# A six-layer local-attention network on eight cores: the norm's root moved from VectorE to ScalarE and GpSimd, the second block arranged by whole layers

## What was changed

The root for q and k goes to other engines: GpSimd puts a floor under the 32 sums, ScalarE takes the logarithm and then the exponential of minus half of it, and GpSimd refines that guess by one Newton step in four operations. Layer norm's root is one power on GpSimd, apart from the first. All lists are ordered anew, and the tiles of the stages shift: in block 0, q and k of a tile are projected and partly transposed in the same step. In block 1 a step is a whole layer: one list has all operations of its four tiles, interleaved with the start or the end of the neighbouring layer, and each tile of the four has its own PSUM banks. The ring of split weights holds 12 chunks instead of 10, two layers' worth. The rope tables of all tiles, loaded once before, are loaded by DMA tile by tile in block 0, into a ring of four. The zeros ahead of the first tile are written once at the start. ScalarE's tables (one for logarithm, exponential, copy and square, one for gelu) are loaded by explicit instructions.

The diff, cut to its core; the lists of block 1 are cut after their start.

```diff
--- before.py
+++ after.py
-ROOTS = 2 * HEADS + 1
+ROOTS = 2 * HEADS
...
-W_RING = 10
+W_RING = 12
+TRIG_RING = 4
...
-        trig_sb = sb("trig_sb", [P, 4, TILES, DH])
+        trig_sb = sb("trig_sb", [P, TRIG_RING, 4, DH])
...
-        STAGES = (5, 5)
-        LAYER_STEPS = (5, 5)
-        NORM_ROOT, LN_ROOT = (1, 1), (3, 3)
-        PV_FIRST = (1, 1)
-        X_LAST_USE = (v_done[0], v_done[0])
-        SPLIT_LAG = (1, 1)
-        OWN_AT = [{0: (4,), 1: (5,)}, {0: (4, 5)}]
-        CHUNKS_AT = [{6 + k: (k,) for k in range(W_RING - W_CHUNKS)},
-                     {2 + k: (2 * k, 2 * k + 1) for k in range((W_RING - W_CHUNKS) // 2)}]
+        STAGES = 5
+        LAYER_STAGES = 3
+        SPLIT_LAG = 1
+        CHUNKS_AT = {4 + k: (k,) for k in range(W_CHUNKS)}
+        PART_CHUNKS = [(0, 1), (2, 3), (4,), (5,)]
...
-        BANKS = [Banks(qk=[0, 4, 5, 2], v=[4, 4], q=[0, 7], k=[7, 3], s=[2, 3],
...
+        BANKS = [[Banks(qk=[1, 5, 4, 3], v=[0, 4], q=[6, 7], k=[6, 6], s=[5, 7], p=[1, 2],
+                        o=[2, 0], y=2, mean=5, var=4, spread=6, gate=6, up=1, down=1)],
+                 [Banks(qk=[2, 4, 0, 2], v=[4, 1], q=[2, 4], k=[5, 0], s=[2, 5], p=[0, 1],
+                        o=[6, 4], y=4, mean=7, var=0, spread=0, gate=0, up=3, down=3),
...
+        X_LAST_USE = [[v_done[0]], [v_done[0], v_done[1], v_done[0], v_done[0]]]
...
+            nothing = [None] * QT
+            layers = [[now.get(t) for t in range(TILES - QT, TILES)] for now in of_layer[DEPTH:]]
+            by_layer = [tuple(layers[s - k] if 0 <= s - k < DEPTH else nothing for k in range(LAYER_STAGES))
+                        for s in range(DEPTH + LAYER_STAGES - 1)]
+            return (by_tile, by_layer), turns, [a for now in of_layer for a in now.values()]
...
+        def w_part(ring, L, k):
+            return ring[:, (L * W_CHUNKS + k) % W_RING, :]
 
         def weights_to_split(blk, s):
-            L, j = TURNS[blk][s] if s >= 0 and TURNS[blk][s] else (2 * DEPTH, None)
-            own = [(L, k) for k in OWN_AT[blk].get(j, ())] if L > 0 else []
-            return own + ([(L + 1, k) for k in CHUNKS_AT[blk].get(j, ())] if L + 1 < 2 * DEPTH else [])
+            if blk == 0:
+                L, j = TURNS[s] if 0 <= s < len(TURNS) else (2 * DEPTH, None)
+                return [(L + 1, k) for k in CHUNKS_AT.get(j, ())] if L + 1 < 2 * DEPTH else []
+            L = DEPTH + s // 4
+            return [(L + 1, k) for k in PART_CHUNKS[s % 4]] if L + 1 < 2 * DEPTH else []
...
             def full_step(at):
+                run(at[1], project_qk, 1)
+                run(at[3], transpose_p, 1)
                 run(at[1], project_qk, 3)
+                run(at[1], project_qk, 2)
+                run(at[2], transpose_k, 0)
+                run(at[3], transpose_p, 0)
+                run(at[2], scores, 1)
+                run(at[3], p_times_v, 1)
                 run(at[4], spread)
-                run(at[3], p_times_v, 1)
-                run(at[2], transpose_q, 1)
-                run(at[2], transpose_k, 1)
+                run(at[2], scores, 0)
                 run(at[3], p_times_v, 0)
-                run(at[2], transpose_k, 0)
-                run(at[2], transpose_q, 0)
-                run(at[0], project_qk, 1)
-                run(at[2], scores, 1)
-                run(at[2], scores, 0)
-                run(at[0], project_qk, 0)
-                run(at[3], project_out)
                 run(at[4], ffn_gate)
-                run(at[3], mean)
                 run(at[4], ffn_up)
                 run(at[2], project_v, 1)
-                run(at[3], variance)
-                run(at[2], transpose_p, 1)
+                run(at[3], project_out)
+                run(at[1], transpose_q, 1)
+                run(at[1], transpose_q, 0)
                 run(at[4], ffn_down)
                 run(at[2], project_v, 0)
-                run(at[0], project_qk, 2)
-                run(at[2], transpose_p, 0)
...
+            def layer_step(at):
+                run(at[2][1], scores, 1)
+                run(at[2][0], transpose_p, 0)
+                run(at[2][0], p_times_v, 1)
+                run(at[2][1], project_v, 0)
+                run(at[2][0], p_times_v, 0)
+                run(at[2][3], project_qk, 1)
+                run(at[2][3], project_qk, 2)
+                run(at[2][3], project_qk, 0)
...
+            def log_sums(a):
+                use_tables("natural_log_exp_and_others")
+                done(act, floor_done, a)
+                before(act, guess_done, a)
+                nc.scalar.activation(root_t[:, :], root_s[:, :], ACT.Ln).then_inc(log_done, 1)
+
+            def first_guess(a):
+                use_tables("natural_log_exp_and_others")
+                done(act, log_done, a)
+                before(act, root_done, a)
+                nc.scalar.activation(guess[:, :], root_t[:, :], ACT.Exp, scale=-0.5).then_inc(guess_done, 1)
+
...
             def full_step(at):
-                run(at[3], place_p, 0)
-                run(at[1], squares, 3)
-                run(at[1], squares, 2)
-                run(at[2], place_q, 1)
-                run(at[2], halo)
+                run(at[3], place_v, 1)
+                run(at[4], ln_squares)
                 run(at[2], place_k, 1)
-                run(at[2], place_k, 0)
-                run(at[2], place_q, 0)
-                run(at[0], squares, 1)
-                run(at[3], place_o)
-                run(at[2], exponentials, 1)
-                run(at[2], exponentials, 0)
-                run(at[0], squares, 0)
-                run(at[4], gelu)
-                run(at[3], ln_squares)
-                run(at[2], place_v, 1)
-                run(at[2], place_v, 0)
-                run(at[2], place_p, 1)
-
-            def short_step(at):
+                run(at[1], squares, 0)
+                run(at[3], place_v, 0)
                 run(at[1], squares, 1)
-                run(at[3], place_p, 1)
-                run(at[1], squares, 0)
-                run(at[3], place_p, 0)
                 run(at[2], place_q, 1)
                 run(at[1], squares, 3)
-                run(at[2], place_k, 1)
+                run(at[3], place_p, 1)
+                run(at[2], place_k, 0)
+                run(at[1], squares, 2)
+                run(at[3], place_p, 0)
+                run(at[1], log_sums)
+                run(at[1], first_guess)
+                run(at[1], halo)
+                run(at[2], exponentials, 1)
                 run(at[3], place_o)
-                run(at[1], squares, 2)
-                run(at[2], place_q, 0)
-                run(at[2], place_k, 0)
...
-            def root(norm, ln, k):
-                if norm is None and ln is None:
-                    return
-                if k == 0:
-                    if norm is not None:
-                        for i in range(4):
-                            done(dve, ssq_done[i], norm)
-                    if ln is not None:
-                        done(dve, eps_done, ln)
-                if k == 2:
-                    if norm is not None:
-                        for i in range(4):
-                            before(dve, norm_done[i], norm)
-                    if ln is not None:
-                        before(dve, spread_done, ln)
-                cols = slice(0 if norm is not None else ROOTS - 1, ROOTS if ln is not None else ROOTS - 1)
-                base = ((norm.norm_root if norm is not None else ln.ln_root)) * ROOT_STEPS + 1
-                root_step(dve, root_done, k, sums[:, cols], 1e-24, ALU.max, inv[:, cols], base).then_inc(root_done, 1)
 
...
             def full_step(s, at):
-                run(at[3], zero_v_halo)
+                run(at[1], sine, 0)
+                run(at[1], sum_squares, 1)
+                run(at[1], sum_squares, 0)
                 run(at[1], sum_squares, 3)
+                run(at[1], cosine, 1)
+                run(at[1], sine, 1)
+                run(at[2], row_max, 1)
+                run(at[1], sum_squares, 2)
+                run(at[2], less_max, 1)
+                run(at[4], over_deviation)
+                run(at[1], cosine, 3)
                 run(at[1], sine, 2)
+                run(at[1], cosine, 2)
+                run(at[2], row_max, 0)
+                run(at[2], less_max, 0)
+                weights(s, 0)
+                run(at[1], sine, 3)
+                run(at[4], hidden)
+                run(at[2], sum_of_exp, 1)
+                run(at[3], add_attention)
+                run(at[2], inverse_sum, 1)
                 run(at[0], round_x)
                 if s == 0:
                     dve_norm_scale(dve, 0, range(1, CHUNKS))
-                weights(s, 0)
-                run(at[4], over_deviation)
-                run(at[1], cosine, 2)
-                run(at[1], cosine, 3)
-                run(at[1], sum_squares, 2)
-                run(at[0], sine, 1)
-                run(at[2], row_max, 1)
-                run(at[2], less_max, 1)
-                run(at[2], row_max, 0)
```

(170 more changed lines are left out.)

649 lines of the change are left out of this document (463 added, 186 removed).

## The computation

```python
# x: 2048 tokens of 128 channels. ffn_net: 6 layers, 16 heads of 64, windows of 32 tokens.
def attn_layer(x, Wqkv, qs, ksc, Wo):
    q, k, v = split(x @ Wqkv)                     # each of 16 heads x 64
    q = q / max(norm(q), 1e-12) * qs              # a root for each head and token
    k = k / max(norm(k), 1e-12) * ksc
    q = q * cos * scale + rotate_half(q) * sin * scale
    k = k * cos / scale + rotate_half(k) * sin / scale
    return local_attention(q, k, v) @ Wo          # a window looks at itself and the one before
def ffn_layer(x, g, bln, W1, b1, W2, b2):
    xn = (x - mean(x)) / sqrt(var(x) + 1e-5) * g + bln      # layer norm's root
    a, gate = split(xn @ W1 + b1)
    return a * gelu(gate) @ W2 + b2
def ffn_net(x):
    for i in range(6):
        x = attn_layer(shift_tokens(x), ...) + x
        x = ffn_layer(shift_tokens(x), ...) + x
    return x
x = x + 0.5 * ffn_net(layernorm(x))               # "block 0" in the kernel
x = x + causal_attention(layernorm(x)) @ Wproj
x = x + 0.5 * ffn_net(layernorm(x))               # "block 1"
```

## Where the time went without the edit

| | before |
|---|---|
| median of 3 runs | 2547.99 us |
| the profiled execution | 2544.48 us, span 2542.6 us |
| spans of the cores | 2533.2 to 2542.6 us |
| PE busy | 2272.1 us (89%) |
| DVE busy | 2136.7 us (84%) |
| ACT busy | 1791.9 us (70%) |
| POOL busy | 1530.8 us (60%) |
| mean granted clock of TensorE, slowest core | 0.961 |

### Profiler output for the unedited kernel

The page is one execution under the profiler, slowest core; times in us unless marked ns, Lnnn a source line. Parts: engine busy times, 40 slices in busy tenths (PEclk is TensorE's granted clock), DMA queues, the critical chain, the costliest instruction groups (busy, mean ns, idle before and its releaser), DMA issues. The chain is left out here.

```text
span 2542.6 us, 72760 instructions; the slowest of 8 cores (2533.2 to 2542.6 us)
## 1 busy us (share of the span) xinstructions
PE 2272.1 (89%) x25237; PEld 1792.3 (70%) x25237; DVE 2136.7 (84%) x5611; ACT 1791.9 (70%) x3201; POOL 1530.8 (60%) x1483
## 2 busy tenths in 40 slices
PE   5999989999899998999989999899997888887777
PEld 4777767777777777777777777777774567675666
DVE  7799998999889998898989999899973398878876
ACT  2678877878777887788778888787873256674544
POOL 4566665766666666676656766666650086666553
PEclk8899999999999999999999999999997899998988
DMA  5011011111111111110111011111110011211100
GB/s 157 27 33 29 27 55 43 29 29 31 51 44 30 30 29 49 46 32 27 30 52 45 27 33 29 50 43 33 29 28 26 1 49 46 62 50 59 54 19 26
DMA packets 56090, 101.03 MB, mean 40 GB/s; under 512 B 8394, under 2 KB 25938, under 8 KB 54067
## 3 DMA queue, kind: packets, MB, share of 16 engines
q1 hardware_dynamic: 55732, 96.37, 12.9%
HBM read 36.45 MB, written 0.13 MB: 14 GB/s over the span
## 5 line engine op out<-in xcount | busy, mean ns | idle before, releaser
L974 POOL TENSOR_TENSOR qk<-qk,inv 128x512 f32<-128x512 f32 x468 | 474.0, 1045 | 246.6 <-DVE inv L682 246.6
L968 POOL TENSOR_TENSOR qk<-raw,scratch 128x512 f32<-128x512 f32 x468 | 588.8, 1280 | 34.5 <-PE bank L339 26.2
L980 POOL TENSOR_TENSOR scratch<-scratch,rinv 128x512 f32<-128x512 f32 x234 | 244.5, 1046 | 430.0 <-DVE rinv L780 422.8
L731 DVE TENSOR_TENSOR scratch<-bank,tab 128x256 f32<-128x256 f32 x936 | 351.1, 416 | 126.4 <-ACT scratch L527 77.0
L327 PE MATMUL bank<-w_hi,x_hi 128*128 128x512 f32 x702 | 331.6, 472 | 43.5 <-POOL x_lo L960 34.1
L527 ACT ACTIVATE scratch<-bank 128x512 f32<-128x512 f32 x468 | 277.3, 595 | 132.0 <-DVE sums L739 93.1
L534 ACT ACTIVATE qz<-bank 64x512 f32<-64x512 f32 x468 | 275.4, 588 | 73.8 <-PE bank L339 71.1
L339 PE MATMUL bank<-identf,qk 128*128 128x128 f32 x1872 | 289.9, 291 | 31.7 <-POOL qk L974 16.2
L721 DVE TENSOR_TENSOR raw<-bank,tab 128x512 f32<-128x512 f32 x468 | 311.0, 680 | 6.3 <-ACT scratch L527 3.2
L739 DVE TENSOR_REDUCE sums<-scratch 128x8 f32<-128x512 f32 x468 | 305.5, 673 | 0.0
L395 PE MATMUL bank<-pT,v_area 128*64 128x64 f32 x7488 | 281.0, 230 | 26.3 <-issue 25.0
(11 more groups left out here) (120 smaller groups left out, 4122.9 us busy)
## 6 DMA issues: line engine op xcount, KB each, us to landing
v_area<-v_area SPq DMA_DIRECT2D x234, 192.0 KB, 2.4
wraw<-w_qkv_dram SPq DMA_DIRECT2D x12, 1536.0 KB, 8.2
v_area<-v_area SPq DMA_DIRECT2D x105, 128.0 KB, 2.3
wo<-w_o_dram SPq DMA_DIRECT2D x12, 512.0 KB, 5.6
w<-w_dram SPq DMA_DIRECT2D x12, 341.0 KB
trig_sb<-trig_dram SPq DMA_DIRECT2D x1, 1536.0 KB, 19.5
w<-w_dram SPq DMA_DIRECT2D x12, 128.0 KB
xm<-x_t_dram SPq DMA_DIRECT2D x1, 1024.0 KB, 5.2
```

Of the source, the lines that this page charges most:

```text
L731: last = nc.vector.tensor_tensor(heads(sinp[:, i, :])[:, :, o * half:(o + 1) * half], heads(banks[bank_of.qk[i]][:, :])[:, :, (1 - o) * ha ...
L968: nc.gpsimd.tensor_tensor(qk[:, i, :], cosp[:, i, :], sinp[:, i, :], ALU.add).then_inc(rope_done[i], 1)
L974: nc.gpsimd.tensor_tensor(heads(qk[:, i, :]), heads(qk[:, i, :]), per_head(rnorm[:, i, :]), ALU.mult).then_inc(norm_done[i], 1)
```

## On the chip

The edit saved 8.5% of the run time.

The kernel after takes 2342.32 us, the median of 4 runs (2341.0 to 2343.17 us); the kernel before takes 2547.99 us, the median of three. The ratio of after to before, compared on the same chip, is 0.915, with a 95% interval of 0.9054 to 0.9246.

The account below looks back on a forecast made before the run. The prediction took TensorE to set block 0's step, with VectorE also nearly full, and block 1 to have gaps. From 2548 us it took 100 us for block 0 and 45 for block 1: 2403 us, range 2310 to 2495.

Parts of the forecast that it names:

- VectorE was nearly full and held TensorE back: Block 0: VectorE 89 to 91% busy, TensorE's remaining 6% mostly waits for it, 33.4 us for xA and 32.0 for xB.
- The sizes of the moved work: Block 0, per step: VectorE loses about 2.7 us, ScalarE gains 0.4 us, GpSimd gains 1.3 us.
- TensorE sets the step: its own work, 18.3 us, and a residual wait of 0.2 us: Block 0: a step falls to 18.5 us, 1.0 us less over 98 steps, about 100 us gained.
- Block 1, I take 45 us: Block 1: order by whole layers, without the empty step at each layer's end, fills 45 of 115 us of gap.
- The rope tables by DMA: Block 0: some 95 loads of 128 KB, each four tiles ahead, on DMA engines 11 to 12% busy, cost nothing.
- The way to the other side: Root chained over three engines, q and k transposed when projected: 0.7 us wait in 117 steps, about 2630 us; slower, chance 0.06.

Follow-up runs that it names:

- idle root: Kernel after, plus the ten root steps repeated on VectorE on buffers nobody reads, real root left on GpSimd and ScalarE: 2716.77 us, ratio to before 1.0661.

## Review

### Why the prediction was right, and where it was mis-sized

The forecast was 2403 us with a range of 2310 to 2495 us, and faster by over 2% with a chance of 0.86. The kernel takes 2342.32 us, within the range, 206 us less than the 2547.99 us before, where the sum had 145 us.

**The main cause.** The gain comes from two parts that are worth something only together: the root of q and k leaves VectorE, and the lists of all engines are in an order that lets TensorE use the time. With the root alone moved to GpSimd and ScalarE in the old order, the kernel took 2543.08 us, the same as before. With the new order alone and the root back on VectorE, it took 2570.55 us, 1% more than before. With both it takes 2342.32 us, a ratio of 0.915 (0.9054 to 0.9246). The order behind the first of these figures is mine, with the new operations put into the old lists at two sets of places; a better one may exist. The same holds for the second figure, where the places of the ten steps in the new lists are mine. So the runs show that the two parts were needed together here, not that no old order could use the move, nor that no new one could carry the old root. What in the new order does it was not taken apart.

What each part does is seen on TensorE in block 0. The new order, with the root still on VectorE, brought TensorE's busy time of a tile from 18.3 to 16.7 us, but the time in which it stood idle rose from 1.2 to 2.5 us. Moving the root inside the new order left the busy time at 16.6 us and took the idle time down to 0.9 us.

**VectorE was nearly full and held TensorE back: right in the new order, in part in the old.** The prediction took TensorE's waits for VectorE as the mark, put all of block 0's gain down to VectorE's freed time, and had no term for the new order there. With the root alone moved in the old order VectorE was relieved by 2.8 us a tile (17.4 to 14.6), yet block 0 ended only 39 us earlier, and block 1 lost 37 us. With four idle sums added to VectorE in the kernel after (2.7 us a tile, nothing else touched), it took 2509.88 us, 167.6 us more. With seven of the root's ten steps left out in the old order, at no price on other engines, it took 2444.29 us, 104 us less than before; that shortened the chain of the root too.

**The sizes of the moved work: nearly right.** VectorE's busy time fell by 2.3 us a tile in block 0 (17.4 to 15.1), where 2.7 us were forecast. The missing 0.4 us are the cast that writes x_hi, which grew from 270 to 709 ns beside a busier GpSimd. GpSimd's rose by 204.2 us over 117 tiles, 1.7 us each, against an estimate of 1.3 us: layer norm's power alone takes 570 ns on a single column. ScalarE's rose by 34.4 us, 0.3 us a tile, against 0.4 us. ScalarE is now 88% busy in block 0 and VectorE 86%; GpSimd, with 83%, and ScalarE appear in TensorE's waits there with 7.8 us each, so neither holds it back much.

**"TensorE sets the step: its own work, 18.3 us, and a residual wait of 0.2 us": this is the step that failed.** The 18.3 us were TensorE's busy time of a tile, taken as its work. The same matmuls kept it busy 16.6 us a tile after the change, with 0.9 us of idle time instead of 0.2 us, and a step takes 17.5 us, not 18.5. So block 0 gave 169 us and not 100 us. The busy time was no floor, it went with the order of the lists: 16.7 us with the root back on VectorE and 16.6 us with the four idle sums, though steps took 19.2 and 18.9 us there. Why matmuls in the old order are busy for longer the runs do not show. The weight loads of a tile took 14.5 us before and after. The Trainium skill, in Perfetto Trace Analysis, section "Identifying the Most-Contended Engine", says that the matmul busy share is no good measure of the distance to the limit, and takes the busy share of LDWEIGHTS, the weight loads, beside the achieved FLOPs. The traces agree: the share of the weight loads was 74.5% from 200 to 1600 us before and is 82.7% after, while the busy share of matmuls went from 94.0 to 94.8% in a kernel whose steps are 10% shorter.

**The range was met partly by luck.** The sum gave block 0 100 us for VectorE's freed time alone; with the root alone moved, block 0 gained 39 us. And it left out what the new order did to TensorE's time of a tile. The two errors went opposite ways. What is left of them, 69 us in block 0, and 8 us the other way in block 1, fitted into the range.

**"Block 1, I take 45 us": right in kind and near in size.** From its first x_lo to the end it went from 516.6 to 479.8 us, 37 us. It too needs both parts: with the root alone moved it lasted 553.5 us, with the new order alone 533.0 us. The arrangement by layers was not run apart from the rest of the order.

**The rope tables by DMA, forecast at nothing:** all 96 loads landed in 2.4 us (median), and TensorE's list of waits in block 0 names none of them. They were not undone alone.

**The way to the other side,** the chain over three engines with each link queued in order: it did not come in the kernel after, but it is real. In the first placement of the moved root in the old order, GpSimd stood 4.3 us a step ahead of layer norm's root and the kernel took 2893.74 us, 13% more than before, at a mean granted clock of 0.90 instead of 0.96. With layer norm's root later in the list it took 2543.08 us.

### What to carry to other kernels

When several engines are 80 to 95% busy and pass tiles to each other in fixed lists, as here, taking work off one of them and ordering the lists anew can belong together; the result of one alone did not tell what the pair gives. Do not take matmul busy time as a floor of the step: it was 16.6 to 18.3 us for the same tile, by the order of the lists, while the weight loads stayed at about 14.5 us in the kernels at full clock. When a small operation is moved into another engine's list, look first at what that engine then waits for: one wait of 4.3 us a step, and the lower clock that came with it, cost 351 us against the better place in the same list, more than the whole change brings.

### What the runs showed of the hardware

**The same small VectorE operations cost twice as much or half as much, by what GpSimd does meanwhile.** Eight of the root's ten steps took 2.3 us a tile in the kernel before (166.82 us for 72 tiles), 1.6 us in the new order with the root on VectorE (116.64 us for 73), and 3.2 us as an idle root beside the real one (212.60 us for 66). One of them, in this last run, by its line (min/median/max ns):

```profile
L834 DVE SCALAR_TENSOR_TENSOR idle_t<-idle_t,idle_s x117: 191/966/970, 43.5 to 2676.3; 128x32 f32<-128x32 f32 x117
```

This one took 191 ns at best and 966 ns as a rule; GpSimd's 128x512 operations take 1045 to 1280 ns each. In the same step (start and length in us):

```profile
1203.99 2.04 POOL L1251 TENSOR_TENSOR qk<-qk,inv 128x512 f32<-128x512 f32 x2 [0.17 <-issue]
1204.30 0.78 DVE L826 TENSOR_TENSOR idle_t<-idle_y 128x32 f32<-128x32 f32 x1
...
1205.11 0.97 DVE L834 SCALAR_TENSOR_TENSOR idle_t<-idle_t,idle_s 128x32 f32<-128x32 f32 x1
```

The second VectorE operation ends at 1206.08 us, 0.05 us after GpSimd's second one; the first ends at 1205.08 us, at the middle of GpSimd's pair. From 200 to 1600 us the trace has 150 operations that write idle_t and are longer than 0.45 us, and each of them began while a GpSimd operation ran and ended within 0.12 us after it. The same is true of the 38 casts to x_hi longer than 0.45 us, of 80, in the kernel after; in the same stretch the kernel before has none. The Trainium skill has a rule for this in SBUF — State Buffer, section "Who interferes with whom": VectorE operations with two SBUF inputs contend with GpSimd instructions that read SBUF, and so can copies, casts and tensor_scalar in their two-port modes, where whoever issues first keeps the shared ports for its whole instruction; tensor_reduce never contends on this chip. By that rule a sum would be the cheap filler and the root the dear one; the traces fit it: the idle sums took 676 ns each, as VectorE's other sums do (678 ns in the kernel after), while the step shown above took up to five times its shortest.

**TensorE's clock fell in the two kernels where it stood idle for 2 to 4 us at a time in every step.** With the idle root, TensorE waited 192.9 us in 66 pieces, 2.9 us each, before its projection. Windows of 2 us around one of them, a wait of 3.58 us that ended at 1206.93 us (window, length, busy PE, PEld, DVE, ACT and POOL, then granted clock, DMA share and GB/s):

```profile
1202.00:1204.00 2.00, 1.36 (x12) 1.13 (x11) 1.97 (x6) 1.96 (x4) 1.43 (x5) 1.00 0.40 91
1204.00:1206.00 2.00, 0.00 (x0) 0.00 (x0) 1.97 (x4) 1.97 (x5) 2.00 (x2) 1.00 0.14 45
1206.00:1208.00 2.00, 1.07 (x3) 0.91 (x4) 1.97 (x5) 0.62 (x1) 0.03 (x1) 0.80 0.00 0
1208.00:1210.00 2.00, 2.00 (x10) 1.90 (x10) 2.00 (x8) 0.63 (x1) 0.73 (x1) 0.50 0.03 8
1210.00:1212.00 2.00, 2.00 (x18) 2.00 (x17) 1.12 (x4) 0.00 (x0) 1.80 (x3) 0.85 0.00 0
1212.00:1214.00 2.00, 2.00 (x18) 1.83 (x16) 1.92 (x5) 1.79 (x3) 1.74 (x3) 1.00 0.00 0
```

The granted clock went to 0.50, 1.2 GHz, for about 3.4 us in all ((0.20 + 0.50 + 0.15) x 2 us / 0.50), after and at the end of the wait, and did so again from 1226 us on, in the next step; the mean of 200 to 1600 us is 0.91. With the root alone moved to GpSimd and ScalarE in the old lists, at the places where the kernel took 2893.74 us, TensorE waited 140.7 us in 63 pieces for the normalised p, 2.2 us each and 2.6 us at most, with a mean clock of 0.92. With the idle sums TensorE waited too, but in pieces of 1.3 us at most, and with the root back on VectorE of 1.8 us at most, and the clock stayed at 1.00 in both. How much of the difference between 2509.88 and 2716.77 us is the clock's and how much the collisions' was not told apart.
